# A two-expert routed FFN on one core: gathered blocks made dense and shared by runs, with its routing, bias and residual steps rearranged

## Chip, cores and metric

One core of a Trainium2 chip. The metric is the device time of one execution in microseconds; the program runs on this core alone.

## What is computed

`x` (64 x 5000) goes through 16 masked matrices to `h` (64 x 16 x 128), that is 1,024 tokens of 128 values. An attention over the 16 tokens of each sample is added, and then a mixture of experts:

```python
h = einsum('bg,egp->bep', x, weight * mask) + bias
h = h + attn(layernorm(h))
t = layernorm(h).reshape(1024, 128)
shared = sum over 2 experts of gelu(t @ sw1.T + sb1) @ sw2.T + sb2     # 512 hidden values
probs = softmax(t @ gate_w.T + gate_b)                                 # 8 experts, top 2 kept
routed = sum over the 2 kept experts of prob * (gelu(t @ rw1.T + rb1) @ rw2.T + rb2)
out = h + shared + routed
```

Everything is float32. Each token has two (token, expert) pairs, 2,048 in all. How many pairs an expert gets is known only on the chip.

## The kernel before

**Up to 113 us** the masked product streams 39 tiles of 128 rows of `x`, mask and weights (8,960 bytes a row) through a ring of six: SyncE loads, VectorE masks (L281), TensorE multiplies (L864). Then come layernorms and attention, up to `t_tok`, the normed tokens (129 to 133 us). Nothing in these stages is changed.

**Router.** TensorE forms the logits in PSUM bank 6 (`router_logits`). VectorE picks two experts per token (`choose`, L713 to L732). TensorE counts, for each pair, the pairs ahead of it in its expert (`router_places`). `assign` (L734 to L776) rounds each expert's count up to whole blocks of 128 and gives each pair a block and a slot in it: 2,048 pairs in 16 blocks would do, and rounding up adds up to 7, so NB = 23 blocks. `slot_of` (L759), `in_block` (L762) and `id_in` (L767) are one-hot matrices from which TensorE forms, per block and slot, the id of the pair (`router_ids`, L1002). `addresses` (L778 to L792) makes of it the gather rows `src`, the expert of each block `e_at`, a one-hot `block_e`, and the scatter rows `dst`. With `block_e` TensorE picks each block's hidden bias (`bias_of_blocks`, L1012), which VectorE copies to `block_b1` (L831).

**Blocks.** SyncE stores the tokens to `t_dram` twice, once per kept expert, and a spare part. GpSimd gathers 128 rows per block into `t_rows` (L416, AHEAD = 9 blocks ahead), scatters finished blocks to `y_dram` (L423), and takes turns between the two from block 0 on; rows of a block that hold no pair go to a spare part of `y_dram`. SyncE reads the block's expert into a register (L346) and loads that expert's two matrices (512 KB, L350) into one of WRING = 8 buffers `w`. Loads 2 to 7 also wait for the gather two blocks before.

For block b, TensorE turns the gathered rows (`t_block`, L1022), VectorE copies them from bank 7 to `tb` (L802), TensorE does the four up products (`block_up`, L1032, bank b % 2), ScalarE four gelus with the bias (L537), TensorE the four down products (`block_down`, L1043, bank 6), VectorE copies them to `y_rows` (L807). Matmuls are float32, and the profile counts two records each, so x8 is a group of four. The order on TensorE is written out: in turn b it does `block_up(b + 1)`, `t_block(b + 2)`, `block_down(b)`.

**Work put between them.** The shared experts are four units k (expert k // 2, token half k % 2), each four `up(k, fb)` (L964) and four `down(k, n)` (L972) into bank 4 + k % 2. Units 0 and 1 and the ups of unit 2 lie in the router; the downs of unit 2 among blocks 0 to 3; the last unit's ups (`up(LAST, ...)`) in blocks 7, 10 and 13 and behind block 22, its downs after that. In blocks 2 and 3 TensorE turns the pair weights (`cw_turned`, L1051), and ScalarE copies them; in block 5 and at the end it adds with them the second biases (`last_biases`, L1060). `pair_weights` (L809 to L828) runs on VectorE before block 0. ScalarE makes eight diagonal matrices of pair weights (`pair_diag`, L560).

**End.** Tokens are in two halves. When the scatters have landed, `y_in` is reloaded (L297, L302). For the first half VectorE adds bank 4 and `h2` (L843), then the two weighted rows (L846, L853), pieces 0 and 2 of the output. For the second, TensorE adds all into bank 5: identity x `h2` (L1117), the downs of the last unit, diagonals x rows (L1123, L1129); ScalarE copies bank 5 out (L581) and stores it.

Of the kernel before, what the change touches and what calls it, by code (L numbers as in the profile page):

```python
# [39 lines left out]
NB = PAIRS // P + NR - 1  # L40
# [17 lines left out]
def build(nc, tiles, rest, experts, shared_bias, routed_b1, last_bias, gate_w, gate_b, out):  # L58
    ctx = ExitStack()
    with ctx:  # L60
# [22 lines left out]
        base = place("base", [P, TILES // 2, P], F32, 86016)  # L83
# [15 lines left out]
        in_block = place("in_block", [P, TOPK * TILES, NBW], BF16, 110592)  # L99
        id_in = place("id_in", [P, TOPK * TILES, 2, NBW], BF16, 111360)  # L100
        passed = place("passed", [P, NBW, NR], F32, 112896)
        cw_cols = place("cw_cols", [NBIAS, TOK], F32, 118816)
# [3 lines left out]
        tb = place("tb", [P, 2, P], F32, 147488)  # L106
        diag = place("diag", [P, TOPK, TILES // 2, P], F32, 149536)
        g = place("g", [P, 2, FF], F32, 165920)
        t_rows = place("t_rows", [P, NB, P], F32, 170016)
        top = [181792]  # L110
# [19 lines left out]
        b1_rows = sb("b1_rows", [NR, FF])  # L130
# [15 lines left out]
        block_no = sb("block_no", [P, NBW])  # L146
        block_at = sb("block_at", [P, NBW])
        tri = sb("tri", [P, 2, NR, NR])
        pair_id = sb("pair_id", [P, TILES * TOPK, 2], BF16)
        dump = sb("dump", [P, NBW])  # L150
        n_up = sb("n_up", [P, NR], I32)
        n_blocks = sb("n_blocks", [P, NR], I32)
        tri_n = sb("tri_n", [P, 2, NR, NR])
        starts = sb("starts", [P, 2, NR])
# [3 lines left out]
        pos_of = sb("pos_of", [P, TOPK * TILES], I32)  # L158
        first = sb("first", [P, TOPK, TILES])
        cw_part = sb("cw_part", [P, 4, TILES])  # L160
# [5 lines left out]
        e_of = sb("e_of", [P, NBW])  # L166
        e_at = sb("e_at", [P, NBW], I32)
        row_no = sb("row_no", [P, 1])
        block_e = sb("block_e", [NR, NBW])
        block_b1 = sb("block_b1", [P, FB, NBW])  # L170
        src = sb("src", [P, NBW], I32)
# [995 lines left out]
```

## Time and profile before

| | |
|---|---|
| Time, median of 3 runs | 220.31 us (220.18 to 220.65) |
| The profiled execution's own time | 220.37 us |
| Its span, first to last instruction | 218.6 us |
| Granted TensorE clock, mean | 0.999 |
| Busy: TensorE matmul, VectorE, ScalarE, GpSimd | 178.6, 137.8, 58.9, 54.2 us |
| DMA | 63.76 MB, 292 GB/s over the span |

Views are read like this. A timeline row has start, length, engine, line, operation, tensor written <- read, count, and in brackets the idle time ahead of it with what ended it. The chain of waits is followed back from the last instruction: start, length, engine and line. The windows view has, for a stretch, each engine's busy time (and instructions), the granted clock as a share of 2.4 GHz, the share of time that the 16 DMA engines were busy, and GB/s. PE is TensorE, PEld its weight loads, DVE VectorE, ACT ScalarE, POOL GpSimd, SP SyncE; a q behind a name is its queue of DMA issues. Lengths of matmuls in a timeline overlap; the chain has their pace.

### The profile page before, as it was taken

To read this page: it belongs to the slowest core of one execution; us is meant where nothing else is said; L and a number is where in the kernel's file an instruction comes from. 1 tells how busy PE (TensorE), PEld (TensorE's weight loads), DVE (VectorE), ACT (ScalarE), POOL (GpSimd) and SP (SyncE) were. 2 spreads that over 40 slices of the span, in tenths; PEclk is the share of its full clock that TensorE was granted. 3 is DMA by queue.
4 is the path that set the end of the run, shared out by engine and by line. 5 is a ranking of instruction groups with operands and counts; after the bars stand their busy time and mean duration, and the time that the engine had idled before them with its cause. 6 is when DMAs were issued, how large, how long until landed. Compare 5 with 4: busy or idle time off the path is not lost.

```text
span 218.6 us, 3179 instructions
## 1 busy us (share of the span) xinstructions
PE 178.6 (82%) x1092; PEld 107.1 (49%) x1092; DVE 137.8 (63%) x228; ACT 58.9 (27%) x153; POOL 54.2 (25%) x76
## 2 busy tenths in 40 slices
PE   0299977777777777777888979999999999999993
PEld 0023211111111111111238866568999999999793
DVE  0699888888888888888967895893122222223303
ACT  2000000000000000000026765763337576666411
POOL 6000000000000000000200120007777777777710
PEclk9999999999999999999999999999999999999999
DMA  6999999999999999999962014004999979782163
GB/s 233 357 426 423 425 423 421 423 421 421 423 426 426 421 421 423 423 423 419 399 224 93 1 52 145 0 0 132 277 355 374 312 224 346 250 270 70 60 204 99
DMA packets 14290, 63.76 MB, mean 292 GB/s; under 512 B 2499, under 2 KB 4053, under 8 KB 9533
## 3 DMA queue, kind: packets, MB, share of 16 engines
q1 hardware_dynamic: 11846, 59.80, 70.0%
q0 software_dynamic: 1472, 3.02, 4.6%
q10 hardware_dynamic: 960, 0.79, 1.1%
q8 instruction: 7, 0.11, 0.3%
q14 instruction: 5, 0.04, 0.1%
HBM read 60.51 MB, written 3.09 MB: 291 GB/s over the span
## 4 chain that ended last, share of the span: by engine, by line
PE 49%; DMA 33%; DVE 12%; ACT 2%; issue 1%; POOL 1%; SPq 0%; POOLq 0%; ACTq 0%
DMA ring<-tiles_dram 30%; PE psum L1032 9%; PE psum L864 9%; PE psum L1043 9%; DVE ring L281 8%; PE psum L964 5%; PE psum L972 5%; DMA rest_tile<-rest_dram 3%; PE psum L904 2%; PE psum L898 2%; PE psum L1022 1%; PE psum L929 1%; DVE slot_of L759 1%; DVE rest_tile L281 1%; PE psum L1060 1%
## 5 line engine op out<-in xcount | busy, mean ns | idle before, releaser
L281 DVE TENSOR_TENSOR ring<-ring 128x2048 f32<-128x2048 f32 (+2 forms) x44 | 89.7, 2058 | 13.1 <-DMA ring<-tiles_dram 13.0
L864 PE MATMUL psum<-ring 128*64 128x512 f32 x312 | 76.7, 615 | 23.5 <-DVE ring L281 23.4
L864 PEld LDWEIGHTS psum<-ring 128*64 128x64 f32 x312 | 19.9, 138 | 81.0 <-DVE ring L281 54.8
L537 ACT ACTIVATE g<-psum,block_b 128x128 f32<-128x128 f32 x92 | 26.2, 368 | 23.1 <-PE psum L1032 23.1
L447 ACT ACTIVATE h_rows<-psum 128x512 f32<-128x512 f32 x1 | 0.6, 597 | 111.2 <-PE psum L864 111.2
L416 POOL DMA_INDIRECT t_rows<-t_dram,src x23 | 23.7, 1031 | 27.3 <-DVE dst L791 20.6
L281 POOL TENSOR_TENSOR ring<-ring 128x512 f32<-128x512 f32 x1 | 1.7, 1728 | 103.2 <-DMA ring<-tiles_dram 103.2
L1043 PE MATMUL psum<-w,g 128*128 128x128 f32 x184 | 24.5, 276 | 0.5 <-ACT g L537 0.5
L423 POOL DMA_INDIRECT y_dram<-y_rows,dst x23 | 23.0, 1000 | 7.1 <-issue 6.1
L1032 PE MATMUL psum<-tb,w 128*128 128x128 f32 x184 | 24.3, 275 | 0.0
L1043 PEld LDWEIGHTS psum<-w,g 128*128 128x128 f32 x184 | 22.6, 192 | 2.2 <-issue 1.4
L1032 PEld LDWEIGHTS psum<-tb,w 128*128 128x128 f32 x184 | 22.4, 192 | 0.0
L802 DVE COPY tb<-psum 128x128 f32<-128x128 f32 x23 | 6.7, 292 | 22.3 <-PE psum L1022 22.3
L807 DVE COPY y_rows<-psum 128x128 f32<-128x128 f32 x23 | 6.7, 291 | 20.5 <-PE psum L1043 20.5
L964 PE MATMUL psum<-t_cols,sw 128*128 128x512 f32 x32 | 16.0, 606 | 0.0
L972 PEld LDWEIGHTS psum<-sw,act 128*128 128x128 f32 x128 | 15.0, 192 | 1.0 <-issue 1.0
L972 PE MATMUL psum<-sw,act 128*128 128x128 f32 x128 | 15.4, 275 | 0.0
L864 PE MATMUL psum<-rest_tile 9*64 9x512 f32 x8 | 3.7, 1069 | 9.7 <-DVE rest_tile L281 9.7
L519 ACT ACTIVATE act<-psum,shared_b 128x512 f32<-128x512 f32 x12 | 8.2, 686 | 6.7 <-PE psum L964 6.7
L904 PE MATMUL psum<-ident 128*128 128x128 f32 x60 | 7.7, 275 | 0.0
L904 PEld LDWEIGHTS psum<-ident 128*128 128x128 f32 x60 | 7.2, 192 | 0.0
L281 DVE TENSOR_TENSOR rest_tile<-rest_tile 9x2048 f32<-9x2048 f32 x1 | 2.3, 2279 | 7.4 <-DMA rest_tile<-rest_dram 7.4
(157 smaller groups left out, 121.5 us busy)
## 6 DMA issues: line engine op xcount, KB each, us to landing
ring<-tiles_dram SPq DMA_DIRECT2D x37, 1120.0 KB, 11.8
w<-experts_dram SPq DMA_DIRECT2D x23, 512.0 KB, 5.5
sw<-experts_dram SPq DMA_DIRECT2D x2, 512.0 KB, 12.2
t_dram<-h_rows SPq DMA_DIRECT2D x4, 256.0 KB, 2.7
ring<-tiles_dram SPq DMA_DIRECT2D x3, 256.0 KB, 10.7
ring<-tiles_dram SPq DMA_DIRECT2D x1, 608.0 KB, 10.7
ring<-tiles_dram SPq DMA_DIRECT2D x1, 512.0 KB, 11.6
t_rows<-t_dram,src POOLq DMA_INDIRECT x23, 5.3
```

The source lines that it names most:

```text
L281: return eng.tensor_tensor(w, w, m, ALU.mult)
L416: eng.indirect_dma_start(out=t_rows[:, b, :], out_offset=None, in_=t_dram[:, :], in_offset=bass.IndirectOffsetOnAxis(ap=src[:, b:b + 1].bi ...
L423: eng.indirect_dma_start(out=y_dram[:, :], out_offset=bass.IndirectOffsetOnAxis(ap=dst[:, b:b + 1].bitcast(U32), axis=0), in_=y_rows[:, b, ...
L519: eng.activation(act[:, k % 2, fb * HALF:(fb + 1) * HALF], banks[fb][:, :], ACT.Gelu, bias=shared_b[:, c:c + 1]).then_inc(gelu_done, 1)
L537: n = eng.activation(g[:, b % 2, cols], banks[b % 2][:, cols], ACT.Gelu, bias=block_b1[:, fb, b:b + 1])
L802: eng.tensor_copy(tb[:, b % 2, :], banks[7][:, 0:P]).then_inc(tb_copied, 1)
L864: return eng.matmul(banks[n // 2][el * B:(el + 1) * B, :], tile[0:parts, P:W0], tile[0:parts, c:c + 512], start=start, stop=stop)
L904: eng.matmul(banks[bank][:, 0:P], ident[:, :], ident[:, :], start=True, stop=True)
L964: eng.matmul(bank[:, :], sw[:, x, fb * P:(fb + 1) * P], t_cols[:, cols], start=True, stop=True)\
L972: mm = eng.matmul(banks[4 + q][:, n * P:(n + 1) * P], act[:, q, fb * HALF + n * P:fb * HALF + (n + 1) * P], sw[:, x, FF + fb * P:FF + (fb ...
L1032: mm = eng.matmul(banks[b % 2][:, fb * P:(fb + 1) * P], w[:, b % WRING, fb * P:(fb + 1) * P], tb[:, b % 2, :], start=True, stop=True)
L1043: mm = eng.matmul(banks[6][:, 0:P], g[:, b % 2, fb * P:(fb + 1) * P], w[:, b % WRING, FF + fb * P:FF + (fb + 1) * P], start=fb == 0, stop= ...
```

## The change

The 2,048 pairs, sorted by expert, now fill 16 blocks densely (BLOCKS). A **run** is a block with one of the experts that it holds: at most 16 + 7 = 23, so NB is 23 as before. A block is gathered and turned once and kept in `tb_all`; each run copies its block from there into `tb` (a ring of 4, three ahead), at an offset that VectorE has read into registers in four batches (`read_runs`), multiplies all 128 rows with its expert, and scatters those that belong to it. Rows of other experts go to the spare part.

The router makes token ids first (`router_tokens`, for the gathers) and pair ids later (`router_ids`, for the scatters). Expert weights, second bias (broadcast to 128 rows) and first bias lie in one array, so one load of 1,156 values a row (578 KB) brings all; ScalarE and VectorE take the biases from it. The shared second biases are summed by GpSimd and added to `h2` by VectorE ahead of `choose`. `bias_of_blocks`, `cw_turned`, `last_biases` and the identity product of the end go. `t_block` and `block_down` alternate between two banks each. All four `up(LAST, ...)` lie behind the last run. At the end VectorE adds bank 5, `h2` and the diagonals' products (now in banks 7 and 6), and each of four pieces is stored by itself. Tokens are stored once to `t_dram`.

```diff
+BLOCKS = PAIRS // P
+NB = BLOCKS + NR - 1
 NBW = NB + 1
-SPARE = TILES * TOPK
-WE = 2 * FF
+B2 = 2 * FF
+B1 = B2 + P
+WE = B1 + FB
 AHEAD = 9
 LAST = NS * 2 - 1
-CW_TURN, BASE_TURN = (2, 3), 5
-LAST_UP = (7, 10, 13)
+LAST_BANKS = (2, 1, 3, 0)
+TURN_BANKS, OUT_BANKS, SUM_BANKS = (7, 2), (6, 3), (7, 6)
 DIAG_TURN = (4, 5, 6, 7, 8, 10, 12, 14)
 WRING = 8
-NBIAS = NR + NS
+TRING = 4
+READS = (5, 11, 17, NB)
+READ_TURN = (0, 6, 12)
 OUT_PIECES = ((0, 2), (4, 6), (2, 4), (6, 8))
...
-        for k in range(TOPK):
-            eng.dma_start(t_pairs[:, k, HT[q], :], t_tok[:, HT[q], :]).then_inc(t_stored[q], 16)
-        if q == 0:
-            eng.dma_start(t_dram[0:SPARE, :].rearrange("(p t) d -> p t d", t=2), t_tok[0:SPARE // 2, 0:2, :])\
-               .then_inc(t_stored[q], 16)
+        eng.dma_start(t_dram.rearrange("(p t) d -> p t d", t=TILES)[:, HT[q], :], t_tok[:, HT[q], :])\
+           .then_inc(t_stored[q], 16)
     eng.wait_ge(experts_known, 1)
     for b in range(1, NB):
-        e = eng.value_load(e_at[0:1, b:b + 1], min_val=NS, max_val=NX - 1)
+        e = eng.value_load(e_at[0:1, b:b + 1], min_val=0, max_val=NR - 1)
         if 2 <= b < WRING:
             eng.wait_ge(gathered[b - 2], 16)
-        after(eng, b_down, b - WRING + 1)
-        eng.dma_start(w[:, b % WRING, :], experts[bass.ds(e, 1)].rearrange("a p c -> (a p) c"))\
+        after(eng, y_ready, b - WRING + 1)
+        eng.dma_start(w[:, b % WRING, :], routed[bass.ds(e, 1)].rearrange("a p c -> (a p) c"))\
            .then_inc(w_loaded[b % WRING], 16)
...
     for q in range(2):
-        eng.wait_ge(t_stored[q], 16 * T_STORES[q])
-    eng.wait_ge(ids_ready, 1)
+        eng.wait_ge(t_stored[q], 16)
+    eng.wait_ge(src_ready, 1)
     for b in range(AHEAD):
         gather(b)
-    eng.wait_ge(ids_ready, 2)
+    eng.wait_ge(dst_ready, 1)
     for b in range(NB):
-        if b + AHEAD < NB:
+        if b + AHEAD < BLOCKS:
             gather(b + AHEAD)
         scatter(b)
...
             n = eng.activation(g[:, b % 2, cols], banks[b % 2][:, cols], ACT.Gelu,
-                               bias=block_b1[:, fb, b:b + 1])
+                               bias=w[:, b % WRING, B1 + fb:B1 + fb + 1])
         n.then_inc(b_gelu, 1)
...
-        if b in CW_TURN:
-            cw_copy(CW_TURN.index(b))
-        if b in LAST_UP:
-            last_gelu(LAST_UP.index(b))
         if b in DIAG_TURN:
             pair_diag(DIAG_TURN.index(b))
-    last_gelu(FB - 1)
+    for fb in range(FB):
+        last_gelu(fb)
...
+    def add_last_biases():
+        eng.wait_ge(b2_ready, 1)
+        eng.wait_ge(t_ready[0][1], 1)
+        eng.wait_ge(t_ready[1][1], 1)
+        eng.tensor_tensor(h2[:, :, :], h2[:, :, :],
+                          b2_sum[:, :].rearrange("p (o d) -> p o d", o=1).to_broadcast([P, TILES, P]), ALU.add)\
+           .then_inc(h2_biased, 1)
...
     def assign():
...
-        link(eng.tensor_scalar(n_up[:, :], at[:, TILES, :], 1.0, float(P - 1), ALU.max,
-                               ALU.add))
-        link(eng.tensor_scalar(n_blocks[:, :], n_up[:, :], 7, None, ALU.arith_shift_right))
-        n = n_blocks[:, :].rearrange("p (o f) -> p o f", o=1).to_broadcast([P, 2 * NR, NR])
-        link(eng.tensor_tensor(tri_n[:, :, :, :].rearrange("p h e f -> p (h e) f"),
-                               tri[:, :, :, :].rearrange("p h e f -> p (h e) f"), n, ALU.mult))
...
-            s = eng.tensor_tensor(pos_of[:, k * TILES:(k + 1) * TILES], pos[:, 0:TILES], pos[:, TILES:], op)
-        link(s)
...
+        eng.tensor_tensor(slot_of[:, :, :], over(column[:, :], P), wide(pos_bf[:, :], P), ALU.is_equal)
+        link(eng.tensor_tensor(in_block[:, :, :], over(block_no[:, :], BLOCKS), wide(pos_block[:, :], BLOCKS),
                                ALU.is_equal))
...
+        numbers(token_in, in_block, token_id, BLOCKS).then_inc(slots_ready, 1)
+    def runs():
+        link(eng.tensor_scalar(cuts[:, :], starts[:, :], 7, None, ALU.arith_shift_right))
+        link(eng.tensor_tensor(passed[:, :, :], run_less[:, :, :],
+                               cuts[:, :].rearrange("p (o e) -> p o e", o=1).to_broadcast([P, NBW, NR]), ALU.is_ge))
         link(eng.tensor_reduce(e_sum[:, :], passed[:, :, :], AX.X, ALU.add))
-    def addresses():
+        eng.tensor_scalar(e_at[:, :], e_sum[:, :], 1.0, None, ALU.subtract).then_inc(experts_known, 1)
+    def sources():
+        eng.wait_ge(tokens_done, 1)
+        with nc.allow_low_precision(reason="whole numbers below 1024"):
+            eng.tensor_reduce(src[:, :], banks[6][:, 256:256 + 2 * BLOCKS].rearrange("p (h b) -> p b h", h=2),
+                              AX.X, ALU.add).then_inc(src_ready, 1)
...
+    def destinations():
         eng.wait_ge(ids_done, 1)
...
+        link(eng.tensor_reduce(ids[:, :], banks[6][:, 320:320 + 2 * NBW].rearrange("p (h b) -> p b h", h=2),
+                               AX.X, ALU.add))
+        link(eng.scalar_tensor_tensor(out=spare[:, :], in0=ids[:, :], scalar=0.0, in1=dump[:, :],
                                       op0=ALU.is_equal, op1=ALU.mult))
-        eng.scalar_tensor_tensor(out=dst[:, :], in0=src[:, :], scalar=-float(TILES * TOPK), in1=spare[:, :],
-                                 op0=ALU.add, op1=ALU.add).then_inc(ids_ready, 1)
+        eng.scalar_tensor_tensor(out=dst[:, :], in0=ids[:, :], scalar=-float(TILES * TOPK), in1=spare[:, :],
+                                 op0=ALU.add, op1=ALU.add).then_inc(dst_ready, 1)
+    add_last_biases()
     choose()
     assign()
-    addresses()
...
-        after(eng, b_up, b - 1)
+    runs()
+    sources()
+    pairs_of_runs()
+    def t_block_keep(b):
+        after(eng, tb_copied, b)
         eng.wait_ge(tb_turned, b + 1)
-        eng.tensor_copy(tb[:, b % 2, :], banks[7][:, 0:P]).then_inc(tb_copied, 1)
+        eng.tensor_copy(tb_all[:, b * P:(b + 1) * P], banks[TURN_BANKS[b % 2]][:, 0:P])\
+           .then_inc(tb_kept, 1)
+    def run_copy(b, at):
+        after(eng, b_up, b - TRING + 1)
+        eng.wait_ge(tb_kept, min(b + 1, BLOCKS))
+        eng.tensor_reduce(tb[:, b % TRING, :],
+                          tb_all[:, bass.ds(at, P)].rearrange("p (s o) -> p s o", o=1), AX.X, ALU.max)\
+           .then_inc(tb_copied, 1)
     def block_out(b):
         eng.wait_ge(b_down, b + 1)
-        eng.tensor_copy(y_rows[:, b, :], banks[6][:, 0:P]).then_inc(y_ready, 1)
+        eng.tensor_tensor(y_rows[:, b, :], banks[OUT_BANKS[b % 2]][:, 0:P], w[:, b % WRING, B2:B1], ALU.add)\
+           .then_inc(y_ready, 1)
...
+    block_of = [0]
+    def read_runs(n):
+        b = len(block_of)
+        eng.wait_ge(blocks_known, 1)
+        block_of.extend(nc.values_load_multi_w_load_instructions(
+            b_at[0:1, b:n], engines=[eng.engine], min_val=0, max_val=(BLOCKS - 1) * P)[1])
+    read_runs(READS[0])
+    destinations()
     for q in range(2):
-        eng.wait_ge(t_stored[q], 16 * T_STORES[q])
-    for b in range(-2, NB):
-        if b + 2 < NB:
-            t_block_copy(b + 2)
+        eng.wait_ge(t_stored[q], 16)
+    for b in range(-3, NB):
+        if b + 3 < BLOCKS:
+            t_block_keep(b + 3)
+        if b + 3 < NB:
+            run_copy(b + 3, block_of[b + 3])
+        if b == READ_TURN[0]:
+            read_runs(READS[1])
         if b >= 0:
             block_out(b)
-    eng.wait_ge(base_done[0], 1)
-    link(eng.tensor_tensor(base[:, :, :], tiled(banks[4][:, :]), h2[:, HT[0], :], ALU.add))
+        if b == 1:
+            pair_weights()
+        if b in READ_TURN[1:]:
+            read_runs(READS[1 + READ_TURN.index(b)])
...
     eng.wait_ge(lower_loaded[0], 16)
     for t in range(TILES // 2):
         s = eng.scalar_tensor_tensor(out=base[:, t, :], in0=y_in[:, t, :], scalar=cw_pair[:, 0, t:t + 1],
                                      in1=base[:, t, :], op0=ALU.mult, op1=ALU.add)
     link(s)
+    eng.wait_ge(down_done, 4)
+    link(eng.tensor_tensor(base[:, HT[1], :], tiled(banks[5][:, :]), h2[:, HT[1], :], ALU.add))
     for n in (0, 2):
         t0, t1 = OUT_PIECES[n]
...
-            bank = banks[2 + fb % 2]
-            eng.wait_ge(gelu_done, FB * k + max(fb - 1, 0))
-            eng.wait_ge(cw_copied, 2)
+            bank = banks[LAST_BANKS[fb]]
+            if fb == 0:
+                eng.wait_ge(tb_kept, BLOCKS)
+            if fb == 2:
+                eng.wait_ge(y_ready, NB - 1)
...
     def t_block(b):
         eng.wait_ge(gathered[b], 16)
-        if b == 0:
-            eng.wait_ge(bias_copied, 1)
-        after(eng, tb_copied, b)
-        eng.transpose(banks[7][:, 0:P], t_rows[:, b, :], ident[:, :]).then_inc(tb_turned, 1)
+        after(eng, tb_kept, b - 1)
+        eng.transpose(banks[TURN_BANKS[b % 2]][:, 0:P], t_rows[:, b, :], ident[:, :]).then_inc(tb_turned, 1)
...
     def block_down(b):
-        after(eng, y_ready, b)
+        after(eng, y_ready, b - 1)
         if b == 0:
-            eng.wait_ge(ids_ready, 2)
+            eng.wait_ge(dst_ready, 1)
         eng.wait_ge(b_gelu, b + 1)
         for fb in range(FB):
-            mm = eng.matmul(banks[6][:, 0:P], g[:, b % 2, fb * P:(fb + 1) * P],
+            mm = eng.matmul(banks[OUT_BANKS[b % 2]][:, 0:P], g[:, b % 2, fb * P:(fb + 1) * P],
                             w[:, b % WRING, FF + fb * P:FF + (fb + 1) * P], start=fb == 0, stop=fb == FB - 1)
         mm.then_inc(b_down, 1)
...
     t_block(0)
...
     block_up(0)
     t_block(1)
     down(2, 1)
+    t_block(2)
     block_up(1)
-    t_block(2)
     down(2, 2)
+    t_block(3)
     block_down(0)
     block_up(2)
-    t_block(3)
     down(2, 3)
+    t_block(4)
     block_down(1)
     for b in range(2, NB):
+        if b + 3 < BLOCKS:
+            t_block(b + 3)
         if b + 1 < NB:
             block_up(b + 1)
-        if b + 2 < NB:
-            t_block(b + 2)
-        if b in CW_TURN:
-            cw_turned(CW_TURN.index(b))
-        if b == BASE_TURN:
-            last_biases(0, True).then_inc(base_done[0], 1)
-        if b in LAST_UP:
-            up(LAST, LAST_UP.index(b))
         block_down(b)
-    up(LAST, FB - 1)
-    last_biases(1, False)
-    for n in range(4):
-        eng.matmul(banks[5][:, n * P:(n + 1) * P], ident[:, :], h2[:, 4 + n, :], start=False, stop=False)
+    for fb in range(FB):
+        up(LAST, fb)
     for n in range(4):
         down(LAST, n)
     eng.wait_ge(diag_ready, len(DIAG_TURN))
     eng.wait_ge(lower_loaded[1], 16)
-    for n in range(4):
-        eng.matmul(banks[5][:, n * P:(n + 1) * P], diag[:, 0, n, :], y_in[:, TILES // 2 + n, :],
-                   start=False, stop=False)
-    for piece in (1, 3):
-        eng.wait_ge(y_loaded[piece], 16)
-        for t in range(*OUT_PIECES[piece]):
-            n = t - TILES // 2
-            mm = eng.matmul(banks[5][:, n * P:(n + 1) * P], diag[:, 1, n, :], y_in[:, TILES + t, :],
-                            start=False, stop=t == TILES - 1)
-    mm.then_inc(base_done[1], 1)
+    eng.wait_ge(y_ready, NB)
+    for k in range(TOPK):
+        for i, piece in enumerate((1, 3)):
+            if k == 1:
+                eng.wait_ge(y_loaded[piece], 16)
+            for j, t in enumerate(range(*OUT_PIECES[piece])):
+                mm = eng.matmul(banks[SUM_BANKS[i]][:, j * P:(j + 1) * P], diag[:, k, t - TILES // 2, :],
+                                y_in[:, k * TILES + t, :], start=(k, j) == (0, 0), stop=(k, j) == (1, 1))
+            if k == 1:
+                mm.then_inc(base_done, 1)
...
```

## Rows read from the trace of the kernel before

**Rows 1.** Windows view: PE, PEld, DVE, ACT, POOL busy, clock, DMA share, GB/s
```profile
150.00:200.00 50.00, 50.00 (x427) 47.87 (x426) 12.42 (x47) 28.78 (x95) 38.39 (x39) 1.00 0.85 281
```

**Rows 2.** Chain of waits, inside the block stage: start us, us, what
```profile
165.88 0.44 PE psum L1051 x4
...
170.11 1.08 PE psum L1060 x8
...
175.18 0.86 PE psum L964 x2
176.04 0.89 PE psum L1043 x8
176.93 0.89 PE psum L1032 x8
177.82 0.11 PE psum L1022
```

**Rows 3.** Timeline of GpSimd: its first gather, its last scatter
```profile
147.75 1.25 POOL L416 DMA_INDIRECT t_rows<-t_dram,src  x1 [20.55 <-DVE dst L791]
...
207.30 0.98 POOL L423 DMA_INDIRECT y_dram<-y_rows,dst  x1 [0.37 <-DVE y_rows L807]
```

**Rows 4.** Timeline of TensorE, block 22's down product
```profile
205.57 1.13 PE L1043 MATMUL psum<-w,g 128*128 128x128 f32 x8 [0.49 <-ACT g L537]
```

**Rows 5.** Timeline of TensorE, the router's ids
```profile
145.95 0.58 PE L1002 MATMUL psum<-id_in,slot_of 128*128 128x48 bf16 x16 [0.32 <-DVE id_in L767]
```

**Rows 6.** Timeline of VectorE, router
```profile
135.61 0.22 DVE L717 TENSOR_TENSOR lg<-psum,gate_b_sb 128x64 f32<-128x64 f32 x1 [1.21 <-PE psum L983]
...
140.14 0.28 DVE L744 TENSOR_REDUCE starts<-tri_n 128x16 f32<-128x128 f32 x1
...
144.94 0.96 DVE L767 TENSOR_TENSOR id_in<-in_block,pair_id 128x768 bf16<-128x768 bf16 x1
...
147.09 0.18 DVE L786 TENSOR_SCALAR e_at<-e_of 128x24 int32<-128x24 f32 x1
```

**Rows 7.** Chain of waits, before the block stage
```profile
147.54 1.04 PE psum L1012 x8
...
154.07 0.11 PE psum L1022
```

**Rows 8.** Timeline of VectorE, the end
```profile
206.94 0.68 DVE L843 TENSOR_TENSOR base<-psum,h 128x512 f32<-128x512 f32 x1
...
213.91 1.14 DVE L853 SCALAR_TENSOR_TENSOR out_sb<-y_in,cw_pair,base 128x128 f32<-128x128 f32 x4
```

**Rows 9.** Chain of waits, the end
```profile
208.64 1.09 PE psum L1117 x8
209.73 3.57 PE psum L972 x32
213.30 1.03 PE psum L1123 x8
214.33 0.91 PE psum L1129 x8
215.26 0.60 ACT out_sb L581
```

**Rows 10.** Page, costliest groups, VectorE's copy of a turned block
```profile
L802 DVE COPY tb<-psum 128x128 f32<-128x128 f32 x23 | 6.7, 292 | 22.3 <-PE psum L1022 22.3
```

**Rows 11.** Page, DMA issues: KB each, median us from issue to landing
```profile
w<-experts_dram SPq DMA_DIRECT2D x23, 512.0 KB, 5.5
...
t_rows<-t_dram,src POOLq DMA_INDIRECT x23, 5.3
```

**Rows 12.** Windows view, 160 to 170 us (columns of rows 1)
```profile
160.00:165.00 5.00, 5.00 (x47) 4.92 (x47) 1.05 (x5) 2.60 (x9) 3.87 (x4) 1.00 1.00 334
165.00:170.00 5.00, 5.00 (x46) 4.78 (x45) 1.37 (x5) 3.13 (x11) 3.99 (x4) 1.00 1.01 383
```

**Rows 13.** Timeline of SyncE, first weight load behind a read
```profile
148.24 0.35 SPq L350 DMA_DIRECT2D w<-experts_dram  x1
```

More of the change, by code:

```diff
@@ L55, with build @@
 FAR = -3.0e38
-def build(nc, tiles, rest, experts, shared_bias, routed_b1, last_bias, gate_w, gate_b, out):
+def build(nc, tiles, rest, shared, routed, shared_b1, shared_b2, gate_w, gate_b, out):
     ctx = ExitStack()
@@ L195, in build @@
         h_summed = sem("h_summed")
-        small_loaded = [sem(f"small_loaded{n}") for n in range(5)]
+        small_loaded = [sem(f"small_loaded{n}") for n in range(4)]
         const_step = sem("const_step")
@@ L236, in build @@
         down_done = sem("down_done")
-        gathered = [sem(f"gathered{b}") for b in range(NB)]
+        gathered = [sem(f"gathered{b}") for b in range(BLOCKS)]
         scattered = sem("scattered")
@@ new lines, in sources, with pairs_of_runs @@
+            def sources():
[3 more added lines that the diff above has]
+                                      AX.X, ALU.add).then_inc(src_ready, 1)
+            def pairs_of_runs():
+                link(eng.tensor_tensor(run_block[:, :], run_next[:, :], e_sum[:, :], ALU.subtract))
+                eng.tensor_scalar(b_at[:, :], run_block[:, :], float(BLOCKS - 1), float(P), ALU.min, ALU.mult)\
+                   .then_inc(blocks_known, 1)
+                link(eng.tensor_tensor(pos_run[:, :], pos_block[:, :], top_w[:, :, :].rearrange("p k t -> p (k t)"),
+                                       ALU.subtract))
+                eng.tensor_tensor(first[:, 0, :], pos[:, 0:TILES], pos[:, TILES:], ALU.is_lt)
+                link(eng.tensor_tensor(first[:, 1, :], pos[:, 0:TILES], pos[:, TILES:], ALU.is_gt))
+                for k in range(TOPK):
+                    eng.scalar_tensor_tensor(out=pair_id[:, k * TILES:(k + 1) * TILES, 1], in0=first[:, 1 - k, :],
+                                             scalar=float(TILES), in1=tile_no[:, :], op0=ALU.mult, op1=ALU.add)
+                link(eng.tensor_tensor(in_run[:, :, :], over(run_no[:, :], NBW), wide(pos_run[:, :], NBW), ALU.is_equal))
+                numbers(id_in, in_run, pair_id, NBW).then_inc(runs_ready, 1)
@@ L1079, in _ @@
             up(2, 0)
+            router_tokens()
+            for fb in (1, 2, 3):
+                up(2, fb)
+            down(1, 0)
             router_ids()
-            up(2, 1)
-            bias_of_blocks()
-            for fb in (2, 3):
-                up(2, fb)
-            for n in range(4):
+            for n in (1, 2, 3):
                 down(1, n)
```

255 lines of the change are left out of this document (113 added, 142 removed).

## The prediction

> **What bounds the kernel now.** I read the windows view first. From 150 to 200 us TensorE is busy for all 50 us, at 2.4 GHz, while VectorE is busy for 12, ScalarE for 29 and the DMA queues for 0.85 [rows 1]. The chain of waits says the same: every piece of the block stage is TensorE's. A block costs a transposition of 0.11, an up product of 0.89 and a down product of 0.89, and strewn between them lie 0.44 (turning the pair weights, twice), 1.08 (their biases) and 0.86 (one `up(LAST)`, three times) [rows 2]. What TensorE no longer does there shortens the kernel, if nothing else is close behind.
>
> GpSimd is close behind. It issues its first gather at 147.75 and its last scatter at 207.30, 46 indirect DMAs, so one every 59.55 / 45 = 1.32 us, and before the last it idled only 0.37 [rows 3]. Its 46 x 1.32 = 60.7 us is a second full engine. With TensorE's work cut alone, GpSimd would hold the end. The change cuts both, and that decides my sign.
>
> **TensorE up to the end of block 22's down product (call it D, 205.57 + 1.13 = 206.70 before [rows 4]).**
> - Ids: before, 0.58 for 16 products after 0.32 idle for VectorE [rows 5]. After, two such groups (`router_tokens`, 32 columns, and `router_ids`, 48): +0.55. The idle goes: `assign` loses two operations at the head, the min/max pair, a third of `in_block` and of `id_in` (0.96 for 768 elements; 512 are left, some 0.3 less [rows 6]), about 1.2 us together, so `slots_ready` comes at 144.7, before TensorE asks. -0.32.
> - `bias_of_blocks`: -1.04 [rows 7].
> - Seven transpositions, 7 x 0.11: -0.77. `cw_turned`, 2 x 0.44: -0.88. `last_biases(0)`: -1.08. Three `up(LAST)`, 3 x 0.86: -2.58, moved behind D [all rows 2].
> - `add_last_biases` goes ahead of `choose` on VectorE: 1024 elements, from 0.68 for 512 [rows 8] about 1.2 us. The cover is the 1.21 us idle before L717 [rows 6]. If it is gone, all 1.2 us delay the router; I take 0.1.
>
> Sum -0.32 + 0.55 - 1.04 - 0.77 - 0.88 - 1.08 - 2.58 + 0.1 = -6.0, so D = 200.7. The number of runs is 23 as before, so the 46 products stay, and the 0.5 us that block 22 waits for its gelu [rows 4] stays too.
>
> **Behind D.** Before: one up (0.86), biases 1.08, identity x h2 1.09, downs 3.57, two groups of diagonals 1.03 and 0.91, to D + 8.5, then ScalarE's copy to D + 9.16 (215.26 + 0.60) [rows 9]. After: four ups 3.44; the last gelu (L552, like the others about 0.7) now has no biases to hide behind, and I give 0.25 for it; downs 3.57, so down(LAST) ends at D + 7.26. The diagonals need another 1.8: D + 9.06. But VectorE comes later. It waits for down(LAST), adds bank 5 and h2 (0.68), has the four products of pieces 0 and 2 in front (1.14) [rows 8], and only then adds pieces 1 and 3, 256 columns each, some 0.42 and 0.33 between the 0.29 of 128 columns [rows 10] and the 0.68 of 512: 7.26 + 0.14 + 0.73 + 1.14 + 0.75 = D + 10.0. That is 0.86 later than before. The rows reload in time: VectorE took them at 213.91 or sooner, D + 7.2 [rows 8], and TensorE now asks at D + 8.2. The store's halves overlap; I cost them at nothing.
>
> **Sum.** 220.37 (profiled execution, 218.6 span and 1.8 around it) - 6.0 + 0.9 = 215.2. The median of the runs is 0.06 under the profiled one: 215.1. Bounds of this sum: without the 0.25, the 0.1 and with VectorE at TensorE's D + 9.06, 213.8; with `add_last_biases` uncovered and 0.6 us more in the tail, 217.
>
> **The other queues.**
> - GpSimd: 39 indirect DMAs, 39 x 1.32 = 51.5 us, from about 147.2 (`src` is ready 0.5 us sooner) to 198.7; it catches up with TensorE near block 18 and then waits for `y_rows`. The last scatter is no later behind D than before. The three iotas more lie in its first 5 us, the `b2_sum` in its idle before the attention.
> - Gathers: nine at 1.32, then one per 2.65 (gather, scatter). Gather 15 starts at 147.2 + 12.0 + 6 x 2.65 = 175.1 and lands 5.3 later [rows 11], 180.4. TensorE's queue comes to block 15's transposition after `t_block(0)` (154.07 [rows 7] - 0.9 = 153.2) + 15 x 0.11 + 3.57 + 25 x 0.89 = 180.7. So 0.3 us in hand, and since TensorE works in order it stalls on what it only needs three blocks later.
> - Weight loads grow from 512 to 578 KB: 22 x 592 kB + 39 x 65.5 kB = 15.6 MB. The rate at full queues is 383 GB/s in one stretch and 334 in the one before it [rows 12]: 40.7 us by the first. From the second load (about 151.6, behind `gathered[0]`) to the last up at 197.4 there are 45.8. It fits with 5 us over; at 334 it takes 46.7 and is late by 1. Eight buffers, each free some 11 us before its use, cover a landing of 5.5 [rows 11]. Waiting for `y_ready` instead of `b_down` costs the loads 0.3 of those 11.
> - VectorE per block: keep 0.29, run copy 0.29 (a 128-element reduce took 0.28 [rows 6]), result with bias 0.29 [rows 10]: 0.87 of 1.89. `pair_weights` moves into block 1: some twelve small operations, 2 us, with run copies three ahead. TensorE next needs VectorE for `t_block(7)` 3.9 us after down(1), so it is hidden.
> - Register reads on VectorE: no row has one there. Between nothing and the 0.97 from the end of `e_at` (147.27 [rows 6]) to SyncE's first issue behind its read (148.24 [rows 13]) per register. Behind block 6 the batch of six has 2.8 us before `block_up(10)` needs a run copy. I take the batch as one wait of 0.97 and little per further register, under 2.8: nothing, because the reads of a batch stand side by side and none needs the one before.
>
> The Trainium skill (Runtime: NRT & Kernel Launch, section Instruction fetch mechanics) gives about 200 ns per register, even in bulk, for register loads from HBM. By it a batch of six takes 1.2 us, also under the slack, and the sum stays; it speaks against the rival below. These loads come from SBUF, and no row here shows theirs.
>
> **Rivals.**
> 1. *Transfers come late* (25%). Gathers 12 to 15 or the heavier weight loads stall TensorE. For: 0.3 us in hand for gather 15, queues at 1.00 and 1.01 [rows 12], 13% more bytes per load. Against: gathers no longer compete after block 15, and no TensorE wait on a DMA stands in the chain now. Price: landing at 7 instead of 5.3 us is 1.4 late, 334 GB/s is 1 late, and both can come together: 216.1 to 218.
> 2. *Register reads hold VectorE* (9%), the case on the slower side. At 0.97 per register a batch of six is 5.8 us, 3 more than the 2.8, at blocks 6 and 12; at block 0, with `pair_weights` behind it, as much again; the first five cost 1.5 ahead of block 0. Together 10.5: 215.1 + 10.5 = 225.6. It starts to cost at 2.8 / 6 = 0.47 per register and turns the sign when its stalls pass 5.2, near 0.73. For: the 0.97. Against: it holds a semaphore's passage, a bound check and the DMA issue besides the read.
> 3. *The saving is given back* (4%): the tail does worse than D + 10 and the covers fail together, 219.9 to 220.8, or register reads near 0.7. This is the change that does not do what it says: blocks fewer, but TensorE's queue waits as often as it worked.
>
> **Numbers.** The forecast has 62%: 213.8 to 216. It gives 215.1. The range reaches over most of rival 1 and leaves out the rest of it, rival 2 and 3, and a tail better than my lower bound: 213.5 to 218.5. Measurements of this kernel tell about 0.2% from no change. Faster: 0.62 + 0.25 + a little of 3 = 0.88; same 0.03; slower 0.09.
>
> **What would show it.** Right: TensorE still all busy from 153 to 199; L1012, L1051, L1060 and L1117 gone; 16 transpositions at 0.11; blocks 1.89 apart up to 13 and 1.78 behind; GpSimd idle before its scatters from about block 18; D near 200.7; VectorE's last add at D + 10. Wrong: TensorE idle before transpositions (gathers) or ups with weights as releaser (rival 1); VectorE with gaps over 2.8 us released by nothing, behind blocks 0, 6 and 12, and TensorE waiting for `tb` (rival 2); L717 later than 135.8 (the cover of `add_last_biases`).

## The result, and the profile after

The changed kernel takes 217.34 us (216.89 to 217.90, 4 runs), where the kernel before took 220.48 beside it. The ratio is 0.9847, 95% interval 0.9821 to 0.9873: 1.5% faster. Forecast were 215.1 us, a range of 213.5 to 218.5, and faster with 0.88. The profiled execution took 217.90, with a span of 216.1.

Up to the first block all went as laid out. The chain of waits of the changed kernel (start us, us, what) has the two groups of ids and the first transposition, 1.1 us sooner than in [rows 7]. Each group of ids adds 0.4 us, where the one of [rows 5] added 0.58 behind a wait; in the timeline they are as long as that one (0.56 and 0.57) and overlap what follows:

```profile
145.82 0.39 PE psum L1060 x16
...
149.77 0.40 PE psum L1070 x16
...
152.94 0.11 PE psum L1079
```

What is missing is in the block stage. The timeline of TensorE there has three places where its pace of 0.89 breaks:

```profile
175.16 0.30 PE L1079 MATMUL psum<-ident,t_rows 128*128 128x128 f32 x1
175.66 1.13 PE L1089 MATMUL psum<-tb,w 128*128 128x128 f32 x8 [0.19 <-ACT g L550]
...
183.18 0.33 PE L1079 MATMUL psum<-ident,t_rows 128*128 128x128 f32 x1 [1.53 <-DMA t_rows<-t_dram,src]
...
189.09 1.13 PE L1089 MATMUL psum<-tb,w 128*128 128x128 f32 x8 [0.21 <-DVE tb L835]
```

The biggest is 1.53 us of waiting for the gather of block 15. At 175.66 the bracket names ScalarE's gelu; in the same place of the repeat run it names `tb` (0.19 <-DVE tb L835, at 175.31), as at 189.09 here, and both are VectorE's late run copies (the one at 175.22 ends 0.15 before). The chain of waits leads from there back to VectorE:

```profile
171.48 0.29 DVE y_rows L842
171.77 1.18 DVEq L867
...
172.98 0.19 DVEq L867
...
174.73 0.30 DVE tb_all L828
...
175.43 0.29 DVE y_rows L842
...
175.86 1.01 POOL y_dram L438
...
177.17 5.96 DMA t_rows<-t_dram,src
...
183.18 0.33 PE psum L1079
```

Read it from the end. Block 15's transposition (L1079) waits for a gather that GpSimd started at 177.17, and this one stood behind a scatter. In front of the scatter lies VectorE, which finished block 6's result at 171.77 and then ran nothing until 174.73: that time is "DVEq L867", VectorE's sequencer reading registers. The chain has lines of it, the first of 1.18 us and then one of 0.18 to 0.19 per register, each 0.27 to 0.29 behind the last. The view of that line says what they are (count, then min/median/max ns):

```profile
L867 DVEq FUSED_REGOPS  x22: 183/183/214, 149.1 to 188.2; - x22
L867 DVEq SEQ_ASSERT  x22: 23/23/41, 149.4 to 188.4; - x22
L867 DVEq TENSOR_LOAD <-b_at x4: 1218/1420/1455, 147.9 to 185.4; - x4
```

These are four loads, of 1.22 us for the batch of four registers (at 147.9) and 1.41 to 1.46 for the three batches of six. Then for each register come 0.21 us of register operations and an assertion, with gaps 0.28. A batch of six takes 2.95.

One step of that chain is misleading. The scatter at 175.86 is block 5's, whose result had been there since 169.9, and it waited no longer than the 0.31 that the DMAs around it also have in front of them. GpSimd was behind because of an earlier place, seen in its own timeline (the first row is its first gather):

```profile
147.35 1.61 POOL L431 DMA_INDIRECT t_rows<-t_dram,src  x1 [19.95 <-DVE src L789]
...
159.75 1.00 POOL L431 DMA_INDIRECT t_rows<-t_dram,src  x1 [0.30 <-issue]
162.54 1.02 POOL L438 DMA_INDIRECT y_dram<-y_rows,dst  x1 [1.79 <-DVE y_rows L842]
...
177.17 1.03 POOL L431 DMA_INDIRECT t_rows<-t_dram,src  x1 [0.30 <-issue]
```

Its first scatter waited 1.79 us for block 0's result, which VectorE delivered only behind the batch of reads of block 0. From there on GpSimd goes through its list without a gap, a gather each 2.66 us, so gather 15 starts 1.5 us later than its list allowed.

The end went as forecast, counted from D, the end of block 22's down product (203.45): VectorE's last add ends at 213.53, D + 10.1, behind bank 5 + h2 (L897) and four products (L902). [rows 9] is what stood there before.

```profile
202.32 1.13 PE psum L1100 x8
203.45 3.45 PE psum L1021 x8
...
207.73 3.18 PE psum L1029 x26
...
211.00 0.70 DVE base L897
...
211.73 1.14 DVE out_sb L902 x4
...
213.20 0.33 DVE out_sb L909
```

### The profile page after: what moved, and what is told of

Same layout as the page of the kernel before. It is cut to its first block, busy times and chain, and to the rows that moved or that the text cites. A ratio compares the mean times of both kernels' runs of the same rounds, so it can differ in the third digit from the quotient of the medians.

```text
span 216.1 us, 3196 instructions
## 1 busy us (share of the span) xinstructions
PE 174.4 (81%) x1061; PEld 103.0 (48%) x1061; DVE 143.3 (66%) x248; ACT 57.8 (27%) x150; POOL 48.0 (22%) x73
## 4 chain that ended last, share of the span: by engine, by line
PE 43%; DMA 36%; DVE 11%; DVEq 2%; ACT 2%; issue 2%; POOL 1%; SPq 0%; POOLq 0%; ACTq 0%
DMA ring<-tiles_dram 30%; PE psum L918 10%; DVE ring L288 8%; PE psum L1089 7%; PE psum L1021 7%; PE psum L1029 6%; PE psum L1100 6%; DMA rest_tile<-rest_dram 3%; DMA t_rows<-t_dram,src 3%; DVEq L867 2%; PE psum L958 2%; PE psum L952 2%; PE psum L983 1%; DVE rest_tile L288 1%; PE psum L1041 1%
## 5 line engine op out<-in xcount | busy, mean ns | idle before, releaser
L550 ACT ACTIVATE g<-psum,w 128x128 f32<-128x128 f32 x92 | 26.3, 368 | 24.0 <-PE psum L1089 24.0
L431 POOL DMA_INDIRECT t_rows<-t_dram,src x16 | 16.9, 1054 | 24.5 <-DVE src L789 19.9
L842 DVE TENSOR_TENSOR y_rows<-psum,w 128x128 f32<-128x128 f32 x23 | 6.6, 288 | 19.6 <-PE psum L1100 19.6
L1029 PE MATMUL psum<-sw,act 128*128 128x128 f32 x128 | 15.9, 276 | 0.2 <-ACT act L559 0.2
L1021 PE MATMUL psum<-t_cols,sw 128*128 128x512 f32 x32 | 15.2, 603 | 0.0
L828 DVE COPY tb_all<-psum 128x128 f32<-128x128 f32 x16 | 4.6, 286 | 10.0 <-PE psum L1079 7.0
L835 DVE TENSOR_REDUCE tb<-tb_all 128x128 f32 (+1 forms) x23 | 6.5, 283 | 5.9 <-PE psum L1089 3.4
L1021 PEld LDWEIGHTS psum<-t_cols,sw 128*128 128x128 f32 x32 | 5.5, 190 | 4.3 <-issue 4.3
```

The source lines that it names most:

```text
L431: eng.indirect_dma_start(out=t_rows[:, b, :], out_offset=None, in_=t_dram[:, :], in_offset=bass.IndirectOffsetOnAxis(ap=src[:, b:b + 1].bi ...
L550: n = eng.activation(g[:, b % 2, cols], banks[b % 2][:, cols], ACT.Gelu, bias=w[:, b % WRING, B1 + fb:B1 + fb + 1])
L842: eng.tensor_tensor(y_rows[:, b, :], banks[OUT_BANKS[b % 2]][:, 0:P], w[:, b % WRING, B2:B1], ALU.add)\
L1021: eng.matmul(bank[:, :], sw[:, x, fb * P:(fb + 1) * P], t_cols[:, cols], start=True, stop=True)\
L1029: mm = eng.matmul(banks[4 + q][:, n * P:(n + 1) * P], act[:, q, fb * HALF + n * P:fb * HALF + (n + 1) * P], sw[:, x, FF + fb * P:FF + (fb ...
```

## Experiments

All ran beside the kernel before. The changed kernel once more beside the first three: 217.57 us, ratio 0.9852 (0.9815 to 0.9888).

> The changed kernel itself, beside the three that follow, as their base. Both theories: 217.3 us, ratio 0.985. The trace should again show TensorE waiting some 1.5 us for the gather of block 15, and batches of six register reads of 2.9 to 3.0 us on VectorE.

It waited 1.6 us for gather 15, as both theories have it. In the runs on the changed kernel theory A is that the reads hold the gathers back, and theory B that the heavier weight loads do. In the three runs on the kernel before A is that GpSimd is a second full engine, and B that TensorE alone is the bound.

**No reads.**

```diff
-            read_runs(READS[0])
...
-                    run_copy(b + 3, block_of[b + 3])
+                    run_copy(b + 3, min(b + 3, BLOCKS - 1) * P)
-                if b == READ_TURN[0]:
-                    read_runs(READS[1])
...
-                if b in READ_TURN[1:]:
-                    read_runs(READS[1 + READ_TURN.index(b)])
```

> The run copies take fixed offsets, so no register is read on VectorE; runs 16 to 22 all copy block 15 (this changes the results, no other instruction). Theory A (the reads are what was missed: 3 us in front of block 0's result hold GpSimd back by 1.5 us, and its gathers land late; the batches behind blocks 6 and 12 cost another 0.5 to 1 us): 2.3 us less than the changed kernel, 215.0, ratio 0.975, last down product of the runs near 201.0, GpSimd's first scatter near 161.1, no wait for gather 15 over 0.3. Theory B (the 13 per cent heavier weight loads crowd the queues, gathers land late whatever VectorE does): at most 0.7 less, 216.6, gather 15 still waited for by 1 us or more.

215.42 us, ratio 0.9748 (0.9724 to 0.9772), 2.15 less than the changed kernel beside it. GpSimd's first scatter started at 160.99 and gather 15 at 175.61. A row of its waits of TensorE (us in total, times, longest) shows what is left:

```profile
PE psum L1074 <- DMA t_rows<-t_dram,src: 0.4, 1, 0.4
```

So the reads are 2.15 of the 2.2 us that the changed kernel is above the forecast, and this kernel is within 0.3 us of the forecast's 215.1. What is left of the wait is 0.1 more than theory A allowed.

**The second batch behind block 0's result.**

```diff
-                if b == READ_TURN[0]:
-                    read_runs(READS[1])
                 if b >= 0:
                     block_out(b)
...
-                if b in READ_TURN[1:]:
+                if b in READ_TURN:
                     read_runs(READS[1 + READ_TURN.index(b)])
```

> The second batch of reads (six registers) moved from ahead of block 0's result to behind it; nothing else. Theory A: the first scatter goes out at about 161.1 instead of 162.5, gathers 10 to 15 each 1.4 sooner, the wait for gather 15 falls from 1.5 to under 0.3: 1.4 us less, 215.9, ratio 0.979. Theory B: no change, 217.3.

215.95 us, ratio 0.9775 (0.9749 to 0.9800): 1.6 less, with as many reads as before. GpSimd's timeline has the first scatter and gather 15 each 1.4 us sooner, and TensorE no longer waits for a gather:

```profile
161.16 1.02 POOL L438 DMA_INDIRECT y_dram<-y_rows,dst  x1 [0.30 <-issue]
...
175.78 1.03 POOL L431 DMA_INDIRECT t_rows<-t_dram,src  x1 [0.30 <-issue]
```

**All gathers first.**

```diff
-AHEAD = 9
+AHEAD = 16
```

> All 16 gathers are issued before the first scatter (AHEAD 16); the reads stay. Theory A (GpSimd's alternating order and the late first result together make gather 15 late): gather 15 issued near 167.5 instead of 177.2, no wait of TensorE for gathers, 1.5 us less, 215.8; the scatters start near 169 and catch up by block 20, the last one is not later. Theory B: the gathers fall into the time when the weight queue is fullest, loads 5 to 9 land later, and TensorE waits there: same or slower, 217.3 to 218.5.

215.78 us, ratio 0.9774 (0.9743 to 0.9805). The last gather and the first scatter of GpSimd:

```profile
167.32 1.00 POOL L431 DMA_INDIRECT t_rows<-t_dram,src  x1 [0.30 <-issue]
168.63 1.03 POOL L438 DMA_INDIRECT y_dram<-y_rows,dst  x1 [0.31 <-issue]
```

The scatters start 6 us later and still catch up (the last at 202.19, where the changed kernel has 204.06). Two edits with nothing in common but GpSimd's list gain about the same, and with the gathers among the weight loads, as theory B feared, TensorE waited for no weight load.

**TensorE alone, on the kernel before.** `cw_turned`, `cw_copy` and both `last_biases` are dropped. Not shown are the waits that go with them: VectorE's first sum at the end waits for `down_done`, and TensorE for a small load.

```diff
-                if b in CW_TURN:
-                    cw_turned(CW_TURN.index(b))
-                if b == BASE_TURN:
-                    last_biases(0, True).then_inc(base_done[0], 1)
...
-            last_biases(1, False)
```

> The kernel before without turning the pair weights, without their copies and without both biases products (the second biases of experts and shared experts are left out of the result), TensorE 0.88 + 1.08 + 1.08 = 3.0 us lighter; 46 indirect DMAs as before. Theory A (GpSimd is a second full engine): its last scatter still goes out at 207.2 or later, the reloads land no sooner, TensorE waits for them at the end: 1.1 us less, 219.3, ratio 0.995. Theory B (TensorE alone is the bound): 3.0 less, 217.5, ratio 0.986.

220.94 us, ratio 1.0003 (0.9981 to 1.0025). TensorE is 3 us lighter and nothing is gained, where theory B had 3.0 and theory A 1.1. The timeline of the end shows the last down group, GpSimd's last scatter and the first diagonals:

```profile
206.35 3.74 PE L969 MATMUL psum<-sw,act 128*128 128x128 f32 x32
...
207.56 0.98 POOL L423 DMA_INDIRECT y_dram<-y_rows,dst  x1 [0.30 <-issue]
...
212.72 1.77 PE L1117 MATMUL psum<-y_in,diag 128*128 128x128 f32 x8 [2.63 <-DMA y_in<-y_dram]
```

The scatter starts at 207.56 for all that TensorE was ready sooner (before: 207.30 [rows 3]). That is 59.60 us behind the first gather (147.96), and before it was 59.55: GpSimd's list sets it, and TensorE waits 2.63 us for the reload. Much of theory A's 1.1 was taken by the clock. The windows view (columns of rows 1) across the end of the wait:

```profile
212.00:213.00 1.00, 0.28 (x2) 0.32 (x3) 0.57 (x3) 0.00 (x0) 0.00 (x0) 1.00 1.06 358
213.00:214.00 1.00, 1.00 (x7) 1.00 (x6) 0.96 (x5) 0.00 (x0) 0.00 (x0) 0.51 0.34 110
```

Full rate up to 213, then 0.51, the lower level of 1.2 GHz; the two groups of diagonals take 1.77 and 1.72 in the chain, where [rows 9] has 1.03 and 0.91. That is 1.55 us. By my estimate from these rows ScalarE's last copy would else have ended at 215.28, 0.6 ahead of [rows 9]. The two of the twelve runs whose mean clock stayed at 1.000 took 220.32 and 220.35, 0.4 under the median of the kernel before. So a part of the 1.1 is missing for another reason, which stays open.

**Gathers alone, on the kernel before.**

```diff
-                if b + AHEAD < NB:
+                if b + AHEAD < 16:
...
-                eng.wait_ge(gathered[b], 16)
+                eng.wait_ge(gathered[min(b, 15)], 16)
```

> The kernel before with 16 gathers instead of 23 (blocks 16 to 22 turn block 15's rows again, which changes their results); TensorE's work the same. Theories A and B: no change, 220.4, ratio 1.000; GpSimd idles before its last scatters. If GpSimd alone held the end, it would be 0.3 us or more faster.

220.94 us, ratio 1.0010 (0.9990 to 1.0030), as both said. GpSimd now waits for VectorE's results 14 us in all:

```profile
POOL y_dram L423 <- DVE y_rows L807: 14.0, 14, 1.8
```

**Both cuts on the kernel before.**

> Both cuts on the kernel before: 3.0 us less of TensorE and seven gathers fewer (the results change as in the two runs before). Theory A: the two together give what neither gives alone, 3.0 less, 217.5, ratio 0.986. Theory B: the same as the lighter TensorE alone.

218.47 us, ratio 0.9891 (0.9857 to 0.9925). Each cut alone gives nothing, both give 1.1%. It is 2.4 us and not 3.0, because the next path is close: the chain of its end is the reload, then the last diagonals.

```profile
208.40 2.66 DMA y_in<-y_dram
...
211.10 1.39 PE psum L1123 x8
...
212.52 0.60 ACT out_sb L579
```

That group takes 1.39 for the 0.91 of [rows 9] at a granted clock of 1.00 in all windows from 206 to 214. The waits view has its weight loads 0.3 us behind the reload; what stretched it further is not shown.

```profile
PEld psum L1123 <- DMA y_in<-y_dram: 0.3, 1, 0.3
```

**Reads without the bound check.**

```diff
-                    b_at[0:1, b:n], engines=[eng.engine], min_val=0, max_val=(BLOCKS - 1) * P)[1])
+                    b_at[0:1, b:n], engines=[eng.engine], min_val=0, max_val=(BLOCKS - 1) * P,
+                    skip_runtime_bounds_check_because="b_at is clamped to the last block by its ALU.min")[1])
```

> The changed kernel with the run-time bound checks of VectorE's register reads left out (the values are clamped by the operation that makes them). If the 0.18 and 0.02 us per register behind each load are the check: a batch of six falls from 2.95 to about 1.3 us, block 0's result comes 1.6 sooner, 215.8, ratio 0.978. If only the 0.02 is: 2.8 us a batch, 217.3.

215.29 us, ratio 0.9751 (0.9719 to 0.9783), the same as with no read at all and 0.5 less than expected: I had counted block 0's result alone, and TensorE's waits for `tb` near 175 and 189 are gone too. Only the loads are left on the line; the per-register operations were the check's:

```profile
L867 DVEq TENSOR_LOAD <-b_at x4: 1204/1424/1499, 147.7 to 183.3; - x4
```

**The three cures together** (no check, second batch behind the result, AHEAD 16).

> The three cures on the changed kernel: reads without bound check, second batch behind block 0's result, all 16 gathers ahead of the scatters. Theory A: no wait of TensorE for gathers or for tb is left over 0.1 us, D near 200.8, 214.8 us, ratio 0.973: the removal of all reads (0.9748) is matched or beaten by 0.4 because its rest of 0.4 us for gather 15 goes too. If the cures only overlap: 215.3, as with the check removed alone.

214.74 us, ratio 0.9715 (0.9703 to 0.9728): the lowest median of all, 2.6 us under the changed kernel. It is 0.5 under the run without the check, but that one ran at another time, and their intervals overlap. TensorE's waits in the stage and behind it, all of them:

```profile
PE psum L1099 <- ACT g L550: 0.5, 1, 0.5
PE psum L1028 <- ACT act L559: 0.2, 1, 0.2
```

Both were in the forecast (block 22's gelu, the last gelu of the shared expert). Its block 22 ends at 200.5, the forecast's D was 200.7.

**Smaller weight loads.**

```diff
-                eng.dma_start(w[:, b % WRING, :], routed[bass.ds(e, 1)].rearrange("a p c -> (a p) c"))\
+                n = WE if b < WRING else B2
+                eng.dma_start(w[:, b % WRING, 0:n], routed[bass.ds(e, 1), :, 0:n].rearrange("a p c -> (a p) c"))\
```

> The changed kernel with weight loads of 512 KB from the ninth on, as before (their biases stay those of the slot's first load, so results change); the reads stay. Theory A: the gathers land perhaps 0.3 us sooner, the wait for gather 15 falls from 1.5 to 1.2: 217.0, ratio 0.984. Theory B (queues crowded by the 13 per cent more bytes): the wait falls under 0.5, 216.2, ratio 0.980.

217.35 us, ratio 0.9821 (0.9805 to 0.9837). The wait is as before:

```profile
PE psum L1080 <- DMA t_rows<-t_dram,src: 1.5, 1, 1.5
```

Gathers 10 to 15 landed after 6.0 us in the median here and in the changed kernel run again. The 13% of bytes in those loads are not it: theory B, with its wait under 0.5 and its 216.2 us, falls. The interval leaves room for a gain of a few tenths. The first eight loads stayed large in this run; what they cost was not tried.

**The reads of block 0 twice.**

```diff
+                    nc.values_load_multi_w_load_instructions(
+                        b_at[0:1, READS[0]:READS[1]], engines=[eng.engine], min_val=0, max_val=(BLOCKS - 1) * P)
                     read_runs(READS[1])
```

> The changed kernel with the second batch of reads done twice, so 2.9 us more in front of block 0's result. Theory A: first scatter near 165.4, gather 15 issued near 180.0 instead of 177.2, TensorE's wait for it 1.5 + 2.9 less what TensorE has lost earlier while it waited for tb (about 1.5 at block 4): together 2.9 more, 220.2, ratio 0.998. If reads ahead of block 0's result cost nothing by themselves: 217.4.

220.88 us, ratio 1.0003 (0.9988 to 1.0018): by the ratios 3.4 more than the changed kernel. The dose turned out larger than 2.9: GpSimd waits 5.27 for block 0's result instead of 1.79, 3.5 more. The whole gain of the change is gone. The first scatter and gather 15 stand where expected:

```profile
165.69 1.02 POOL L438 DMA_INDIRECT y_dram<-y_rows,dst  x1 [5.27 <-DVE y_rows L842]
...
180.32 1.03 POOL L431 DMA_INDIRECT t_rows<-t_dram,src  x1 [0.30 <-issue]
```

But TensorE's long wait was elsewhere, not at the gather and not at `tb`: the down products of the third block want the bank that block 0's result has not left yet.

```profile
PE psum L1102 <- DVE y_rows L842: 2.8, 1, 2.8
```

Behind this wait (162.6 to 165.46) the granted clock falls to 0.50, and up product, down product and transposition take 3.5 us (166.56 to 170.09) instead of 1.9. The windows view and the transposition of block 15:

```profile
167.00:168.00 1.00, 1.00 (x7) 1.00 (x7) 0.82 (x7) 0.00 (x0) 0.99 (x1) 0.50 0.65 222
```

```profile
185.85 0.33 PE L1081 MATMUL psum<-ident,t_rows 128*128 128x128 f32 x1
```

That makes TensorE 1.6 us later still, and it meets gather 15 almost as it lands: the weight load there waits 0.2 us for it. Had TensorE lost less on the way, it would have waited the longer for the gather, and that is why the total came out near theory A's although the place was wrong. The three of the twelve runs whose mean clock stayed at 0.999 agree: they took 221.3 to 221.4, no less than the others.

**The order of the tail** (on top of the three cures).

```diff
-            eng.wait_ge(down_done, 4)
-            link(eng.tensor_tensor(base[:, HT[1], :], tiled(banks[5][:, :]), h2[:, HT[1], :], ALU.add))
             for n in (0, 2):
...
+            eng.wait_ge(down_done, 4)
+            link(eng.tensor_tensor(base[:, HT[1], :], tiled(banks[5][:, :]), h2[:, HT[1], :], ALU.add))
```

> As the three cures together, and at the end VectorE does the four products of pieces 0 and 2 before it adds bank 5 and h2, not behind. If the reloads land when down(LAST) ends (their landing near D + 7.6, by the trace of the changed kernel): no change within 0.2, 214.8, because the products can't start sooner. If they land a microsecond sooner: 0.7 less, 214.1.

214.94 us, ratio 0.9725 (0.9712 to 0.9737), no difference from 0.9715. VectorE now starts with the products as soon as the reloads are there:

```profile
207.16 0.61 DVE L899 SCALAR_TENSOR_TENSOR out_sb<-y_in,cw_pair,base 128x128 f32<-128x128 f32 x2 [1.76 <-DMA y_in<-y_dram]
208.26 0.61 DVE L899 SCALAR_TENSOR_TENSOR out_sb<-y_in,cw_pair,base 128x128 f32<-128x128 f32 x2 [0.49 <-DMA y_in<-y_dram]
208.80 0.68 DVE L904 TENSOR_TENSOR base<-psum,h 128x512 f32<-128x512 f32 x1
209.51 0.76 DVE L908 TENSOR_TENSOR out_sb<-psum,base 128x256 f32<-128x256 f32 x2
```

It waits for each of them (the reason in the brackets), and ends at D + 10.0 (200.2 and 210.3 here). The last down group, which it no longer waits for first, runs from 204.50 to 207.67 here. So the products on the first reload start 0.5 us ahead of its end, but those on the second only at 208.26, 0.6 behind it, and bank 5 + h2 comes after them at 208.80. The end hangs on the reloads as much as on VectorE.

## Why the forecast was right in sign and short in size

**The sign** came from two engines being full at once, and from the change cutting both. The runs on the kernel before show it: TensorE cut alone 1.000 (a part of this by the clock), gathers cut alone 1.001, both 0.989. How the change's own 1.5% divides among its parts was not tried.

**The range** held partly by luck. 217.34 lies outside the 213.8 to 216 of the forecast itself and inside the 216.1 to 218 that I had priced for late transfers, and the cause was the register reads, to which I gave 9%.

**Ahead of the blocks.** I put the first transposition at 153.2; it came at 152.94. The two groups of ids cost 0.39 and 0.40 in the chain, less than the 0.58 and 0.55 that I took, because neither stands behind a wait any more. `add_last_biases` took 1.22 us in a gap of 1.21:

```profile
134.50 1.22 DVE L741 TENSOR_TENSOR h<-h,b_sum 128x1024 f32<-128x1024 f32 x1
135.80 0.23 DVE L719 TENSOR_TENSOR lg<-psum,gate_b_sb 128x64 f32<-128x64 f32 x1
```

L719 (before: L717) starts at 135.80 instead of 135.61 [rows 6], but the copy ahead of it was 0.19 later too. Nothing was paid.

**In the blocks**, the step that failed is "Register reads on VectorE", in two ways. The term was mis-sized: I took one wait of 0.97 and little per further register, "under 2.8: nothing"; it was 1.2 to 1.5 for the load and 0.28 per register behind it, 2.95 for six. That is just above the 2.8 us, and TensorE lost about 0.7 near 175 and 0.5 at 189. And I had asked only what TensorE needs from VectorE. GpSimd also waits for VectorE, for block 0's result, and the batch stands in front of it.

That made the second step fail, "0.3 us in hand" for gather 15: it started at 177.17 for 175.1, landed in 5.96 for 5.3, and cost 1.7 us of pace. Of the 2.1 us of start, 1.5 are the wait for block 0's result. The rest stood ahead of it: GpSimd began at 147.35 for 147.2, and its first gather took 1.61, so that the second began 1.91 behind it and not 1.32. Even without reads gather 15 therefore started at 175.61, and TensorE waited 0.4 for it.

The bounds of the term held (between 0 and 0.97 per register), and rival 2 was right about the engine and wrong about the price: I had it at 225.6 with 0.97 a register, and the measured 2.95 for six, 0.49 each, is just over its threshold of 0.47. Its sign, a gap of VectorE over 2.8 us that nothing ended, is there (2.95). Its "first five" registers are four, since the first run needs no read. Rival 1 was right about the place of the wait, gather 15, and wrong about its cause, transfers; with smaller loads the wait stayed.

**D** was forecast at 200.7 and came at 203.45, and the difference is the whole error: 2.75 us of 2.7 in the profiled execution. The three breaks, 0.7, 1.7 and 0.5, less a start 0.3 sooner, account for it. The removal of the reads moved the kernel by 2.15. The 0.4 us that TensorE still waited for gather 15 without reads are gone where all gathers go first, and that kernel, with the other two cures, is at 214.74.

**Behind D** I had D + 10.0 for VectorE's last add, measured D + 10.1. That this end is VectorE's, and not TensorE's at D + 9.06, is confirmed by the chain. What I missed is that the reload is as late. I took it as there by D + 7.2 because VectorE used it at 213.91 then; in the tail order run its second part is there at D + 8.0 (208.24), and doing the products first gains nothing.

**The page's rule** of some 200 ns per register, even in bulk, for register loads from HBM (Trainium skill, Runtime: NRT & Kernel Launch, section Instruction fetch mechanics) I had used to make rival 2 less likely. By it, and by my estimate, a load of six is 1.2 us and one of four 0.8. The loads here, from SBUF, took 1.41 to 1.46 for six and 1.22 for four: near it for six, but not in proportion to the registers. What made a batch cost 2.95 is not in that rule. The run without the bound check shows that it is the check: 0.21 us of operations per register, 0.28 with the gaps, behind the load.

## What to carry to other kernels

When an operation is put in front of another on an engine, list everyone who waits for what stands behind it, and follow the queue with the least in hand, here GpSimd's fixed list of gathers and scatters, rather than only the engine that bounds the kernel. If two engines are about equally full (here GpSimd idled 0.37 us ahead of its last scatter [rows 3], and it has 0.30 there when it waits for nothing), expect little from a cut in one of them, and look for the third path (here scatter, reload, last products) before adding up what the two cuts give. Register reads on an engine with work to do are best done in few instructions, without a check where the value is clamped, and behind the result that others want.

## What was not expected of the hardware

- TensorE, idle for 2.63 us at the end of the lighter kernel before, came back at 0.51 of its clock and took 3.49 us for two groups that otherwise take 1.94. After the idle 2.83 us of the run with the reads twice it fell to 0.50 some 1.3 us into the work and was back at 0.96 in the window from 170 to 171. After the idle 1.53 us of the changed kernel (181.6 to 183.2) the granted clock stayed at 1.00 in its rows.
- A batch of six register reads on VectorE takes 2.95 us with the run-time bound check and about 1.3 without (VectorE idle for 1.26 us there at block 6). A load of four registers took 1.22 us and one of six 1.41 to 1.46, so most of a load does not grow with the registers.
- After a wait TensorE's first group of eight records takes 1.13 us in the timeline for 1.06, and the next starts 0.96 to 0.97 later for 0.89, so each break costs 0.07 more than the wait. The idle time in a bracket is also 0.17 short of what the pace loses, since groups of 1.06 start every 0.89: 1.53 of idle cost 1.7.
